# The last token tile's normalisation and projections, taken from the token phase into attention

**Profiler page.** The page is one execution under the profiler, slowest core; times in us unless marked ns, Lnnn a source line. Parts: engine busy times, 40 slices in busy tenths (PEclk is TensorE's granted clock), DMA queues, the critical chain, the costliest instruction groups (busy, mean ns, idle before and its releaser), DMA issues. The chain is left out here.

```text
span 666.8 us, 13487 instructions; the slowest of 8 cores (660.7 to 666.8 us)
## 1 busy us (share of the span) xinstructions
PE 583.3 (87%) x5455; PEld 209.8 (31%) x5455; DVE 512.1 (77%) x604; ACT 453.0 (68%) x922; POOL 98.7 (15%) x174
## 2 busy tenths in 40 slices
PE   5999985577898989999999999999999999975992
PEld 1222433232332323233332332233333323322551
DVE  0456555899999999999999999999999661207376
ACT  1356242155877878888888888899889888772261
POOL 8003223221210201020010100100100010014001
PEclk9999897589999999999999999999999979995697
DMA  8900423021100000000000000000000020000001
GB/s 250 314 0 4 90 58 68 1 41 30 43 20 15 6 2 4 4 2 5 2 6 1 3 5 2 1 7 1 2 6 2 2 88 2 1 5 21 0 1 50
DMA packets 11709, 19.48 MB, mean 29 GB/s; under 512 B 2824, under 2 KB 9624, under 8 KB 11520
## 3 DMA queue, kind: packets, MB, share of 16 engines
q1 hardware_dynamic: 11216, 17.90, 10.1%
q10 hardware_dynamic: 432, 0.72, 0.4%
HBM read 14.86 MB, written 3.66 MB: 28 GB/s over the span
## 5 line engine op out<-in xcount | busy, mean ns | idle before, releaser
L1156 ACT ACTIVATE probs<-scores 128x512 f32<-128x512 f32 (+5 forms) x784 | 372.5, 538 | 92.1 <-PE scores L1200 82.4
L960 DVE TENSOR_REDUCE part_max<-max_scores 128x2 f32<-128x1024 f32 (+3 forms) x378 | 392.6, 1105 | 14.3 <-PE max_scores L907 10.1
L1227 PE MATMUL out_acc<-probs,v_keys 128*32 128x256 f32 (+3 forms) x2928 | 224.0, 378 | 0.4 <-POOL probs L1108 0.4
L907 PE MATMUL max_scores<-k_rows,q_rows 64*128 64x512 bf16 (+5 forms) x784 | 146.0, 371 | 28.0 <-DVE part_max L960 25.3
L1200 PE MATMUL scores<-q_rows,k_rows 64*128 64x512 bf16 (+5 forms) x784 | 160.8, 357 | 5.7 <-ACT probs L1156 4.6
L1200 PEld LDWEIGHTS scores<-q_rows,k_rows 64*128 64x128 bf16 (+1 forms) x784 | 54.7, 94 | 107.3 <-ACT probs L1156 85.5
L1227 PEld LDWEIGHTS out_acc<-probs,v_keys 128*32 128x32 f32 x2928 | 57.9, 108 | 93.1 <-issue 62.2
L907 PEld LDWEIGHTS max_scores<-k_rows,q_rows 64*128 64x128 bf16 (+1 forms) x784 | 37.6, 94 | 115.7 <-DVE part_max L960 79.4
L1108 POOL TENSOR_SCALAR_AFFINE_SELECT probs<-probs 128x256 f32<-128x256 f32 (+1 forms) x104 | 41.5, 402 | 166.6 <-ACT probs L1156 166.6
L668 DVE TENSOR_TENSOR gated<-gate,image_then_tokens 128x448 f32<-128x448 f32 x36 | 23.8, 706 | 35.5 <-ACT gate L613 31.6
L1085 POOL CAST max_split<-row_max 128x16 bf16<-128x16 f32 x12 | 2.4, 197 | 261.0 <-DVE row_max L924 261.0
(11 more groups left out here) (154 smaller groups left out, 329.3 us busy)
## 6 DMA issues: line engine op xcount, KB each, us to landing
image_then_tokens<-in_x SPq DMA_DIRECT2D x4, 754.0 KB, 15.2
image_then_tokens<-in_x SPq DMA_DIRECT2D x4, 580.0 KB, 13.3
q_rows<-q_parts_dram SPq DMA_DIRECT2D x36, 56.0 KB
consts<-in_constants SPq DMA_DIRECT2D x1, 1792.0 KB, 20.6
q_parts_dram<-q_st SPq DMA_DIRECT2D x7, 168.0 KB, 2.7
k_rows<-k_parts_dram SPq DMA_DIRECT2D x36, 28.0 KB
rotated_then_sums<-heads_dram SPq DMA_DIRECT2D x7, 112.0 KB
normed_then_heads<-heads_dram SPq DMA_DIRECT2D x7, 112.0 KB
```

Of the source, the lines that this page charges most:

```text
L907: last = nc.tensor.matmul(max_scores[to:to + m, n % M_RING, v, 0:keys], q_rows[half(v), g, p, q0:q0 + m], k_rows[half(v), g, k0:k0 + keys] ...
L960: nc.vector.tensor_reduce(part_max[0:m, u % 2, i, :, p, c], max_scores[0:m, n % M_RING, :, 0:keys], AX_X, ALU.max).then_inc(max_used, 1)
L1156: nc.scalar.activation(probs[0:keys, k % P_RING, s, o:width[t]], scores[0:keys, n % S_RING, o:width[t]], ACT.Exp, scale=float(HD) ** -0.5) ...
L1227: last = nc.tensor.matmul(out_acc[VW * s:VW * s + VW, lo:hi], v_keys[0:keys, g, j, v], probs[0:keys, k % P_RING, s, lo:hi], start=(j == 0 ...
```

**Timings so far.**

| | us |
|---|---|
| time, median of 3 runs | 669.08 (666.63 to 669.29) |
| the profiled execution, its own time | 668.75 |
| its span on the slowest core | 666.8 |
| PE busy over the span | 583.3 |
| VectorE (DVE) busy | 512.1 |
| ScalarE (ACT) busy | 453.0 |
| GpSimd (POOL) busy | 98.7 |

**Task.**

```python
# B, C, H, W = 8, 64, 56, 56; txt is (8, 128, 64); S = 56 * 56 + 128 = 3264; NH, NKV, HD = 8, 4, 8
t = _unfold3x3(x)                                       # (8, 3136, 576)
h1 = relu(einsum('bld,dc->blc', t, W1) + b1)
s = sigmoid(einsum('blc,cd->bld', h1, W2) + b2)
h = concatenate([einsum('bld,dc->blc', t * s, W3) + b3, txt], axis=1)

x = layernorm(h)                                        # mean, variance, no weights
q, k, v = heads(x @ Wq.T), heads(x @ Wk.T), heads(x @ Wv.T)
q = q * cos + rotate_half(q) * sin
k = k * cos + rotate_half(k) * sin
attn = softmax(causal(q @ k.T / sqrt(HD)))              # 8 heads, 4 key heads, 3264 x 3264
h = h + (attn @ v) @ Wo.T

x = layernorm(h)                                        # half of the tokens, by a router, get the feed-forward
h = h + x + scatter(gelu(x[top] @ w1 + b1) @ w2 + b2, times the router's weight)
```

**Patch.** The last tile's normalisation, q, k and value projections and rotation leave the end of the token phase. In attention the centring and the variance products take the first two score banks, ahead of and between the first maxima; ScalarE takes square, a copy of the centred tile, and the root from them; VectorE the reciprocal at the start of the fifth unit's maxima; GpSimd multiplies them. The q and k products and the last two value groups are four operations in the ring of maxima, among those of unit 4, and VectorE rotates or copies them out there. The splits on GpSimd and ScalarE of the last two tiles, and the loads and stores that go with them, move likewise to places in attention. Besides, the first five maxima of unit 2 and the turned copies of units 0 and 1 stand in another order ahead of the first step (`FIRST_OPS`), and at most one maximum is put at a spot before unit 2's first step, two after it (there was no bound). `max_scores` is taken up before both phases, and the token phase's `hidden_ps`, `token_ps` and `gate_ps` lie in it. Functions that only move out of `attention` into the file, with the same operations, are left out of the diff.

```diff
@@ -56,6 +56,7 @@
 
 
 AHEAD = 2
+WITH_FIRST = 5
 LEAD = 5
 
 KS = 3
...
@@ -89,7 +90,6 @@
 LEAST = -3e38
 CHUNKS_A_ROUND = 2
 
-LATE_LOADS = 2
 
 SPOTS = 4
 DVE_ELEMENT, DVE_FIXED = 1.04, 155
...
+
+
+def value_group_products(nc, v, values_ps, normed, wv):
+
+    for i, kb in enumerate(V_GROUPS[v]):
+        for e, t0, rows, at in key_pieces(kb):
+            last = nc.tensor.matmul(values_ps[at:at + rows, i * KV * HD:(i + 1) * KV * HD],
+                                    normed[:, t0:t0 + rows], wv[:, KV * HD * e:KV * HD * (e + 1)],
+                                    start=True, stop=True, skip_group_check=True)
+    return last
+
+
...
+def value_group_copies(nc, v, values_ps, v_keys):
+
+    whole = [kb for kb in V_GROUPS[v] if (kb + 1) * P <= S]
...
+FIRST_OPS = MAX_OPS[0] + MAX_OPS[1][0:2] + [(0,)] + MAX_OPS[1][2:] + MAX_OPS[2][0:2] + [(1,)] + MAX_OPS[2][2:WITH_FIRST]
+PROJECTED = 4
+
...
+def projection_products(nc, pe, x, n, which, normed, last_normed, weights):
+
+    pe.wait_ge(x.max_used, n - M_RING + 1)
+    pe.wait_ge(last_normed, 1)
+    if which in ("q", "k"):
+        for turned in range(2):
+            last = nc.tensor.matmul(x.max_scores[:, n % M_RING, turned, 0:CT], weights[turned], normed[:, (CTILES - 1) * CT:],
+                                    start=True, stop=True)
+    else:
+        last = value_group_products(nc, int(which[1]), x.max_scores[:, n % M_RING, 0], normed, weights)
+    last.then_inc(x.max_ready, 1)
+
+
+def rotation_or_values(nc, dve, x, n, which, v_keys, tables):
+
+    dve.wait_ge(x.max_ready, n + 1)
+    if which in ("q", "k"):
+        i = ("q", "k").index(which)
+        dve.wait_ge(x.split.full_ready, 2 * (CTILES - 2) + i + 1)
+        for turned, table in enumerate(tables):
+            nc.vector.tensor_tensor(x.split.rot[:, 2 * i + turned], x.max_scores[:, n % M_RING, turned, 0:CT],
+                                    table[:, (CTILES - 1) * CT:], ALU.mult).then_inc(*((x.max_used, 1) if turned else (x.chain, 1)))
+        x.chained += 1
+        dve.wait_ge(x.chain, x.chained)
+        dve.wait_ge(x.max_used, n + 1)
+        nc.vector.sem_inc(x.split.rot_ready, 1)
+    else:
+        value_group_copies(nc, int(which[1]), x.max_scores[:, n % M_RING, 0], v_keys).then_inc(x.max_used, 1)
+
...
@@ -273,9 +517,8 @@
         eps_sb = sbuf("eps_sb", [P, 1])
         warm = sbuf("sigmoid_warm_up", [P, 1])
 
-        hidden_ps = psum("hidden_ps", [P, TILE])
-        gate_ps = psum("gate_ps", [P, 2, TILE])
...
         def values_at(n):
 
-            return [VALUES_AT[n]] if n in VALUES_AT else []
+            return [0] if n == NT - 1 else []
 
         POST_AT = {0: 0, 1: 1, 4: 2, 5: 3}
...
@@ -336,9 +575,6 @@
                     slots += [("v", v) for v in values_at(n)]
                 slots += [(("q", "k")[stage - 2], m, turned) for m, stage in posts(n, u) if stage >= 2
                           for turned in range(2)]
-        slots += [("v", v) for v in values_at(NT)]
-        slots += [(which, NT - 1, turned) for which in ("q", "k") for turned in range(2)]
-        slots += [("v", v) for v in values_at(NT + 1)]
         slot_of = {op: n for n, op in enumerate(slots)}
 
...
@@ -478,13 +701,12 @@
                         load_group("rotary")
                 load_group("masks")
                 load_group("tail")
-                for m in range(NT - 1):
-                    store_parts(sp, split, m)
-                    if m == 0:
-                        sp.wait_ge(rows_cleared, 2)
-                    if m < NT - LATE_LOADS:
-                        for v in range(GKV):
-                            load_term_rows(sp, split, m, v, 0, TERMS)
+                store_parts(sp, split, 0)
+                sp.wait_ge(rows_cleared, 2)
+                for v in range(GKV):
+                    load_term_rows(sp, split, 0, v, 0, TERMS)
+                store_parts(sp, split, 1)
+                load_term_rows(sp, split, 1, 0, 0, TERMS)
                 sp.wait_ge(group_loaded["tail"], 16)
                 sp.wait_ge(masks_set, 1)
 
...
@@ -584,11 +806,6 @@
                             value_products(pe, n)
                         for m, stage in posts(n, u):
                             product_stage(pe, m, stage)
-                product_stage(pe, NT - 1, 0)
-                value_products(pe, NT)
-                for stage in range(1, 4):
-                    product_stage(pe, NT - 1, stage)
-                value_products(pe, NT + 1)
 
             @block.scalar
...
@@ -631,11 +848,6 @@
                                 activation_stage(act, m, stage)
                         if n >= 2 and u in (0, 2):
                             activation_stage(act, n - 2, 2 if u == 0 else 3)
-                m = NT - 1
-                activation_stage(act, m, 0)
-                activation_stage(act, m - 1, 2)
-                activation_stage(act, m, 1)
-                activation_stage(act, m - 1, 3)
 
             @block.vector
...
@@ -670,6 +882,7 @@
                                             taps, ALU.mult).then_inc(gated_ready, 1)
 
                 nc.vector.memset(eps_sb[:], EPS).then_inc(eps_set, 1)
+                nc.vector.memset(maxima.part_max[:], 0.0).then_inc(maxima.parts_cleared, 1)
                 for n in range(NT):
                     for u in range(SLOTS_T):
                         if u == 0 and n == NT - 1:
@@ -688,10 +901,6 @@
                                 vector_stage(dve, m, stage)
                         for m in norms(n, u):
                             vector_stage(dve, m, 1)
-                value_copies(dve, NT)
-                for stage in (1, 2, 3):
-                    vector_stage(dve, NT - 1, stage)
-                value_copies(dve, NT + 1)
 
             @block.gpsimd
...
@@ -702,8 +911,10 @@
                 nc.gpsimd.memset(v_keys[:].rearrange("p g k v w -> p (g k v) w")[:, :, HD:HD + 1], 1.0).then_inc(values_set, 1)
                 nc.gpsimd.memset(q_rows[:].rearrange("p g k s -> p (g k s)").bitcast(F32), 0.0).then_inc(rows_cleared, 1)
                 nc.gpsimd.memset(k_rows[:], -1.0).then_inc(rows_cleared, 1)
-                for m in range(NT - 1):
-                    sum_and_rest(nc, pool, split, m)
+                for m in range(NT - 2):
+                    sum_turned(nc, pool, split, m)
+                    take_rest(nc, pool, split, m)
+                    take_low(nc, pool, split, m)
 
 
...
+        max_scores = maxima.max_scores
         proj_ps, centred_ps, var_ps = max_scores[:, 0, 0, 0:CT], max_scores[:, 0, 1, 0:CT], max_scores[:, 1, 0, 0:CT]
         out_acc = ctx.enter_context(nc.psum_tensor("out_acc", [P, TILE], F32))
 
-        parts_cleared = sem("partial_maxima_cleared")
-        max_ready = sem("max_slot_ready")
-        max_used = sem("max_slot_used")
-        chain = sem("row_max_steps")
-        split_ready = sem("max_split_ready")
-        rows_copied = sem("max_rows_copied")
-        rows_set = [sem("max_rows_in_q_even"), sem("max_rows_in_q_odd")]
-        row_max_ready = sem("row_max_ready")
+        row_max, max_split, max_rows = maxima.row_max, maxima.max_split, maxima.max_rows
+        max_used, split_ready, rows_copied, row_max_ready = maxima.max_used, maxima.split_ready, maxima.rows_copied, maxima.row_max_ready
+        rows_set = maxima.rows_set
         high_ready = sem("max_high_parts_ready")
+        eps_sb = sbuf("last_eps_sb", [P, 1], F32)
+        eps_set = sem("last_eps_set")
+        last_squared = sem("last_tile_squared")
+        last_inverted = sem("last_tile_inverted")
...
         def reduction_ns(op):
 
+            if len(op) == 2:
+                return {"q": 1300, "k": 1300, "v1": 600, "v2": 900}[op[1]]
             return DVE_FIXED + DVE_ELEMENT * GKV * geometry(op)[3]
 
         slots_at = [tuple([] for _ in range(SPOTS)) for _ in STEPS]
 
-        waiting = [op for u in range(AHEAD, NU) for op in MAX_OPS[u]]
+        waiting = [op for u in range(AHEAD, NU) for op in MAX_OPS[u]][WITH_FIRST:]
+        for behind, which in ((6, "q"), (8, "k"), (10, "v1"), (12, "v2")):
+            waiting.insert(waiting.index(MAX_OPS[PROJECTED][behind]), (PROJECTED, which))
         exp_ns = [GH * (ACT_FIXED + ACT_ELEMENT * (began[k + 1] - began[k])) for k in range(len(STEPS))]
         exp_until = [sum(exp_ns[:k]) for k in range(len(STEPS) + 1)]
         needed, total = {}, 0
@@ -839,7 +1015,7 @@
                 late = [work for work, time in due if time <= 0]
                 pace = max([work / time for work, time in due if time > 0] + [FULL_PACE])
                 owed = max(owed + pace * exp_ns[k] / SPOTS, max(late + [0]))
-                while taken < len(waiting) and owed >= reduction_ns(waiting[taken]) / 2:
+                while taken < len(waiting) and len(slots_at[k][spot]) < (1 if k < first_step[AHEAD] else 2) and owed >= reduction_ns(waiting[taken]) / 2:
                     op = waiting[taken]
                     owed -= reduction_ns(op)
                     given += reduction_ns(op)
```

(149 more changed lines are left out.)

310 lines of the change are left out of this document (145 added, 165 removed).

**Predicted.** VectorE and TensorE together were taken to hold attention. A start 14.3 us sooner less 6.4 us moved gave some 8 us, the early exp at most 1 or 2 more: 660.8 us, 8.3 below 669.08, range 656.5 to 665.5.

**Effect.** New time over old: 0.9959, so close to no change.

The kernel is faster by 0.4%: 666.67 us (median of 14 runs, 665.36 upwards) against 669.85 for the kernel before, ratio 0.9959 with a 95% interval of 0.9945 to 0.9974. That is some 3 us, where 8.3 were predicted, and above the range of 656.5 to 665.5.

What follows compares the result with a forecast made beforehand.

Steps and rivals of the forecast that it cites:

- The start of attention, 14.3 us sooner: Ahead of attention: without the last tile's chain the block ends at about 99.5 to 100 us, so attention begins 14.3 us sooner.
- The work moved onto VectorE, 6.4 us: On VectorE inside attention: reciprocal 2.95 us, two rotations at 1.38 us, value copies about 0.7 us, together 6.4 us.
- the gain by VectorE is 14.3 less 6.4, by TensorE also about 8 us: In attention: the sooner start less the moved work leaves a gain of some 8 us by either engine.
- TensorE's own term, 6.5 us with norm and values: On TensorE: q and k products took 5.58 us at a low clock; with norm and values 6.5 us at full clock.
- The low clock "costs about the same": Early attention: the clock of 0.50 probably comes again under a stretch that VectorE sets, at about the same cost.
- The exp brought forward by 20 us: Start of attention: first exp, at 134.42 us before, comes 20 us or more sooner, adding at most 1 or 2 us.
- The strongest way to a slower kernel, waits of 12 us on top of the moved work: TensorE waits for unit 2's rows, VectorE for ring slots needing GpSimd's product: 12 us more, 673 us; slower by over 0.5%: 0.04.
- The chances: Whole kernel: faster by over 0.5% 0.88, within 0.5% 0.08, slower by over 0.5% 0.04.

**Why the prediction was wrong.**

**The main cause.** The moved projections cost TensorE's time in a stretch where they leave it no room, and the moved reciprocal costs VectorE's time in one where VectorE has none, so both are paid, one behind the other. From the 37th to the 45th reduction of maxima, the stretch with the four moved slots, the kernel before took 8.4 us, with VectorE busy for 8.3 and TensorE for 6.6. The changed kernel took 17.2 us there, with TensorE busy for 16.3 and VectorE for 11.9, and VectorE waited for the moved products. Just ahead of it the reciprocal cost its whole 2.9 us. With the four slots taken out of the ring (their work left out, the reciprocal over 16 columns) the kernel took 656.3 us, 13.6 below the kernel before in the same comparison, and kept its whole lead over it: 12.2 us at the first reduction, 12.7 at the last. With them in, whole, it took 666.7 us. The four slots and the reciprocal thus cost some 10 us of the time.

**The start of attention, 14.3 us sooner: right.** The first product of maxima came at 99.8 us, before at 114.3; by the medians of the eight cores the first reduction came 13.4 us sooner.

**The work moved onto VectorE, 6.4 us: right as a total.** The trace after has 2.9 us of reciprocal, 2.3 of rotation and 1.2 of value copies. The rotations had been put at 2.8 and the copies at 0.7, so two misses of 0.5 us cancelled by luck.

**The step that failed: "the gain by VectorE is 14.3 less 6.4, by TensorE also about 8 us".** It charged each engine for the whole of attention and took what the fuller one loses as the whole price. But the engine that sets the pace changes from place to place, and what is paid is the sum over the places. At the reciprocal VectorE sets it, and 2.9 us were lost. At the four slots TensorE sets it, and 8.7 us were lost: 3.7 at q, 2.5 at k, 1.6 and 0.9 at the value groups. That is 11.5 in all (medians of the cores) where 6.4 were allowed for. Of the 3.5 us of rotation and copies little was paid at the slots: with VectorE's part cut and the products whole they still cost 7.7 us, with the products cut to 16 columns and VectorE's part whole 4.7, with both cut 4.3. The sum also gives 7.9 us, and the forecast of 8.3 has 0.4 more, which no step prices.

**TensorE's own term, 6.5 us with norm and values: too small.** The moved products took it 8.4 us in the slots, and the two products of the norm 2.0 us more beside the first maxima. With the projections a unit later they ran at the full clock, and the products in the slots took 6.9 us.

**A cost that was not in the sum: the place of a slot.** With the four slots in the ring but next to empty the kernel took 663.5 us, against 656.3 with no slots. The products over 16 columns still took TensorE 0.6 to 1.0 us in the q slot and 2.5 in all four, and pieces of the attention steps are placed between the slots. With the order of the change kept and only the slots stripped, the time was 659.5 us, and the four places cost 1.5 us in place of 4.3. So both the pieces of the steps beside the slots and the slots themselves have a part.

**The low clock "costs about the same": wrong, by some 1.6 us.** Before, the granted clock was 0.50 (1.2 GHz) from about 114 to 137 us, under a stretch that VectorE set. After, it was so on most cores from about 106 to 123 and again from 127 to 144, and the q products fell into it: 3.30 us for the two of them, against 1.77 for the two k products at 1.00 (2.4 GHz). That agrees with the Trainium skill, "TensorE: Matmul & The Clock Gate", in its section "What's actually happening", which has these two states. The difference reaches the lead. In a run of the whole change with another placing, the step past q took 3.0 us on three cores at the full clock and 4.6 on three at the low one. But the clock is not the main cause: with the projections a unit later the q and k products ran at the full clock on all eight cores, and the kernel took 666.0 us and lost 11.9 us of its lead. What the clock costs in the slots behind q is open.

**The exp brought forward by 20 us: right** (134.4 to 114.4), and, as the prediction had it, worth little: ScalarE was not what held the stretch. No run takes it by itself.

**The strongest way to a slower kernel, waits of 12 us on top of the moved work, was right in kind and too large.** It looked for the waits at unit 2's rows and at GpSimd's product. Neither showed: the lead was 13.2 us still at the 28th reduction, TensorE waited for no DMA between 99 and 141 us, and GpSimd had the normalised tile at 136.6 us (135.49 and 1.13), 4 us before the first product that reads it. The waits stood at the products themselves, and the five places cost 5.1 us beyond the 6.4 moved.

**The chances.** A gain of 0.4% lies within 0.5%, to which the prediction gave 0.08.

The sum, mended: 13.4 us of start, less 11.5 at the five places, less 1.2 in small steps up to the 44th reduction, is 0.7 us; one microsecond was won later and lost again near 210 us, where the clock fell once. At the last reduction the lead was 0.7 us, against 1.0 between the two profiled executions (668.75 and 667.72) and some 3 between the medians. No trace shows the other 2 us, and these traces may not resolve them: three kernels that keep all of the moved work, placed otherwise, ended the maxima 1.6 to 2.3 us ahead and took 666.0 to 668.2 us.

**What to carry to other kernels.**

When work is moved into a stretch where two engines feed each other through a short ring, don't price it per engine over the whole phase and take the larger sum. Go place by place: ask which engine sets the pace there once the work is in, charge that engine's time, with the low clock if it is low there and with the instructions that are placed around the new one, and add the places up. A producer that was busy for 6.6 of 8.4 us before was full after. Whether a deeper ring, or a place where TensorE has more room, would have kept the lead was not tested. A start that is sooner by 14 us says little by itself: lay the n-th instruction of the pacing engine against that of the kernel before, and see where the lead goes.

**What the runs showed of the hardware.**

A product over 16 columns in fp32 was not cheap. At the low clock two of them (four rows in the trace), with 128 by 128 weights each, took 1.03 us where two of 448 columns took 3.30, a twenty-eighth of the columns for a third of the time. At the full clock they took 0.62 and 1.77. And a busy TensorE is not one that gets on: from 140 to 150 us it was busy for 9.65 of 10 us after the change (5.07 us of that the q and k products, mean clock 0.80), and for 6.10 before it (clock 1.00), and yet ScalarE, which TensorE feeds, came to 4.15 us after and 5.43 before.
